# Second layer's depthwise convolution: one channel block as diagonal products on TensorE, the other in halves on VectorE

**Profile.** How to read it: one execution, slowest core, us unless ns; L and a number is a source line. 1 busy time by engine, 2 the same in 40 slices (tenths; PEclk the granted TensorE clock), 3 DMA queues, 4 the chain that set the end, 5 groups by cost and what they waited for, 6 DMA issues and landing times.

```text
span 719.0 us, 20213 instructions
## 1 busy us (share of the span) xinstructions
PE 633.8 (88%) x9154; PEld 468.0 (65%) x9154; DVE 331.9 (46%) x519; ACT 268.5 (37%) x536; POOL 143.8 (20%) x125
## 2 busy tenths in 40 slices
PE   8976497883899997679999998889999999999997
PEld 5654495682799996465566555665599966555553
DVE  0495835730011110374777778769636752411311
ACT  0353232210323232125566665457644533111223
POOL 9101020013000001712445445600043200000000
PEclk9987678985999999599999999999999999999999
DMA  9200000008998870100000020100000070000001
GB/s 316 106 0 2 4 3 2 1 5 303 406 346 312 337 277 29 52 0 24 26 26 26 27 83 20 45 4 0 2 4 5 5 293 1 1 0 1 0 1 45
DMA packets 20229, 56.38 MB, mean 78 GB/s; under 512 B 4272, under 2 KB 13104, under 8 KB 15792
## 3 DMA queue, kind: packets, MB, share of 16 engines
q1 hardware_dynamic: 19376, 53.00, 20.1%
q0 software_dynamic: 768, 2.10, 0.9%
HBM read 49.57 MB, written 5.52 MB: 77 GB/s over the span
## 4 chain that ended last, share of the span: by engine, by line
PE 70%; DVE 15%; issue 4%; ACT 4%; DMA 3%; POOL 2%; SPq 2%; DVEq 0%; ACTq 0%; POOLq 0%
PE PS L1461 8%; PE PS L1429 6%; PE PS L1501 6%; PE PS L1418 6%; PE PS L1597 6%; PE PS L610 4%; PE PS L1627 3%; PE PS L568 3%; PE PS L1604 3%; PE PS L600 3%; PE PS L578 3%; PE PS L589 3%; PE PS L1310 2%; PE PS L1324 2%; PE PS L249 2%
## 5 line engine op out<-in xcount | busy, mean ns | idle before, releaser
L1461 PE MATMUL PS<-Y,arena 128*128 128x392 f32 x192 | 75.1, 521 | 3.9 <-ACT Y L1190 3.9
L1501 PEld LDWEIGHTS PS<-arena 64*49 64x49 f32 x3584 | 50.8, 124 | 36.6 <-issue 22.2
L1501 PE MATMUL PS<-arena 64*49 64x48 f32 (+2 forms) x3584 | 57.3, 213 | 10.3 <-DVE arena L1749 5.7
L1418 PE MATMUL PS<-arena 128*128 128x128 f32 x448 | 54.8, 283 | 4.0 <-DMA arena<-in_moe_b 3.4
L1418 PEld LDWEIGHTS PS<-arena 128*128 128x128 f32 x448 | 54.2, 199 | 5.6 <-DMA arena<-in_moe_b 4.0
L1744 DVE COPY_PREDICATED arena<-msk,PS 128x768 f32<-128x768 int32 x24 | 44.9, 1870 | 27.3 <-PE PS L1501 27.3
L1184 ACT ACTIVATE arena<-PS,arena 128x128 f32<-128x128 f32 x112 | 31.8, 369 | 64.9 <-PE PS L1418 64.9
L1122 POOL TENSOR_TENSOR arena<-arena 128x384 f32<-128x384 f32 (+1 forms) x32 | 37.7, 1179 | 83.2 <-PE PS L1501 79.5
L1429 PE MATMUL PS<-arena 128*128 128x256 f32 x224 | 50.5, 379 | 0.0
L1461 PEld LDWEIGHTS PS<-Y,arena 128*128 128x128 f32 x192 | 33.9, 192 | 23.9 <-ACT Y L1190 4.2
L392 POOL TENSOR_TENSOR arena<-arena,work 128x512 f32<-128x512 f32 x20 | 25.4, 1270 | 114.0 <-DVE work L700 114.0
(11 more groups left out here) (226 smaller groups left out, 1133.9 us busy)
## 6 DMA issues: line engine op xcount, KB each, us to landing
arena<-in_moe_w SPq DMA_DIRECT2D x28, 1024.0 KB, 6.3
arena<-in_qka_w SPq DMA_DIRECT2D x8, 384.0 KB, 3.0
arena<-in_patches SPq DMA_DIRECT2D x6, 392.0 KB, 5.7
arena<-in_ff_w SPq DMA_DIRECT2D x1, 2048.0 KB, 7.7
arena<-in_ffn_w SPq DMA_DIRECT2D x2, 1024.0 KB, 12.6
by_expert<-arena SPq DMA_DIRECT2D x1, 1792.0 KB, 11.2
arena<-in_moe_b SPq DMA_DIRECT2D x14, 128.0 KB, 7.4
arena<-by_expert SPq DMA_DIRECT2D x14, 128.0 KB, 5.8
```

Source lines behind the costliest of these rows:

```text
L1418: m = nc.tensor.matmul(PS[:, 4 + 2 * (j % 2) + f // 4, (f % 4) * P:(f % 4 + 1) * P], MW1[j % NW][:, k, f * P:(f + 1) * P], XT[:, j % 2, k] ...
L1461: m = nc.tensor.matmul(bank(i % 3), GW[g % 2][:, k, u // 2], half(Y[:, k], u % 2), start=(k == 0), stop=(k == KT - 1))
L1501: m = nc.tensor.matmul(o, K[r, b, :], v, start=True, stop=True)
```

**Old kernel.**

| | before |
|---|---|
| time, median of 3 runs | 722.4 us (719.88 to 723.09) |
| profiled execution, its own time | 720.78 us |
| its span in the trace | 719.0 us |
| TensorE (PE) busy | 633.8 us, 88% of the span |
| VectorE (DVE) busy | 331.9 us, 46% |
| ScalarE (ACT) busy | 268.5 us, 37% |
| GpSimd (POOL) busy | 143.8 us, 20% |
| mean granted clock of TensorE | 0.938 |
| chain that ended last, by engine | PE 70%, DVE 15%, issue 4%, ACT 4%, DMA 3%, POOL 2% |
| L1461 (projections) on that chain | 8% of the span |

**Task.**

```python
def _layernorm(x, axis=-1, eps=1e-05): ...
# second layer, on x = _layernorm(h)
h = rmsnorm(x, norm_in_w)
hc = jax.lax.conv_general_dilated(h.transpose(0, 2, 1), conv_w, (1,), [(KCONV - 1, 0)], ...,
                                  feature_group_count=D)      # KCONV = 4, D = 256, causal
h = jax.nn.silu((hc + conv_b[None, :, None]).transpose(0, 2, 1))
q = (h @ q_w).reshape(bsz, seq, H, DK)                        # H = 16 heads, DK = 64
k = (h @ k_w).reshape(bsz, seq, H, DK)
v = (h @ v_w).reshape(bsz, seq, H, DV)
alpha = jax.nn.sigmoid(h @ alpha_w + alpha_b).reshape(bsz, seq, H, DK)
...
```

**Patch.** The four taps of block 1 become four accumulating products with 128 x 128 matrices that hold the tap's weights on the diagonal (`TAP1`, made by GpSimd from the identity before the scatter of the routing); the bias moves into ScalarE's Silu, which reads the sums from PSUM. VectorE convolves block 0 alone, in halves, and writes the input of block 1 first. The 6 spins at the end of `ln_d` and the 40 after it are left out. The first pair's six pieces go in the order 0, 2, 4, 1, 3, 5, so that three use the first half of the tokens alone, and each waits for its own half.

```diff
--- before.py
+++ after.py
@@ -178,6 +178,7 @@
         NS1, TS1 = at(S0, BL * 4 * BL), at(S0 + 2500, BL * ROW)
         U1 = at(S0 + 8200, H1 * BP * T).rearrange("p (h b t) -> p h b t", h=H1, b=BP)
         D1 = at(S0, H1 * BP * DH).rearrange("p (h b v) -> p h b v", h=H1, b=BP)
+        TAP1 = at(32868, TAPS * P).rearrange("p (j n) -> p j n", j=TAPS)
         XP1 = at(S0, KT * B * 52).rearrange("p (k b t) -> p k b t", k=KT, b=B)
         big = B * TP
         NSET, BT = 4, B * T
@@ -268,7 +269,8 @@
                 for n in range(2):
                     pe.wait_ge(self.s["inverted"], self.v + n + 1)
                     self.spread_out(self.spread_bank + n, self.quarters[n]).then_inc(self.s["spread"], 1)
-                spin(6, 7)
+                if not self.twin:
+                    spin(6, 7)
 
             def spread_out(self, i, quarters):
 
@@ -854,6 +856,7 @@
                                       "turned", "res")]
         ln_d = Norm(H, X, "eps5", twin=True)
         cvw, conv1, silu1 = sem("conv1_in"), sem("conv1"), sem("silu1")
+        taps_ready, conv1_mm = sem("taps_ready"), sem("conv1_mm")
         b1_mm, b1_added, b1_kept, v1_mm, v1_kept = sem("beta1_mm"), sem("beta1_added"), sem("beta1_kept"), sem("v1_mm"), sem("v1_kept")
         g_mm, g_copied, g_kept, g_sum, ss_kept = [sem("g_" + x) for x in ("mm", "copied", "kept", "summed", "sums_kept")]
         lv_mm, lv_kept, lv_act, lv_moving, lv_keys, lv_ends = [
@@ -930,7 +933,8 @@
             gk = at_step(x, tau)
             return [(gk[0] + 2, gk[1] - 1)] if gk is not None and gk[1] and gk[0] + 2 < FT else []
 
-        piece = {(0, _u): _u for _u in range(6)}
+        FIRST = (0, 2, 4, 1, 3, 5)
+        piece = {(0, _u): _i for _i, _u in enumerate(FIRST)}
         for _tau in range(N_STEPS):
             for _x in range(2):
                 for _p in pieces(_x, _tau):
@@ -1083,6 +1087,10 @@
             delta0.pool_clear(pool)
             delta0.pool_apply(pool)
 
+            for j in range(TAPS):
+                nc.gpsimd.tensor_tensor(TAP1[:, j], c("ident"), pcol("conv_w", TAPS + j).broadcast_to([P, P]),
+                                        ALU.mult).then_inc(taps_ready, 1)
+
             pool.wait_ge(sc_step, N_ROUTE)
             pool.wait_ge(cleared, 16)
             for b in range(BP):
@@ -1124,7 +1132,7 @@
                 e0, e1 = eb[:, :, :, 0, q - 1], eb[:, :, :, 1, q - 1]
                 nc.gpsimd.tensor_tensor(e1, e1, e0, ALU.mult).then_inc(lv_ends, 1)
 
-            pool.wait_ge(silu1, 2)
+            pool.wait_ge(silu1, 4)
             for tau in range(N_STEPS):
                 for x in range(2):
                     if at_step(x, tau) is not None:
@@ -1185,9 +1193,11 @@
                                          ACT.Gelu, bias=MB1[j % NW][:, f:f + 1]).then_inc(gelu, 1)
             table_ahead(ACT.Sqrt)
             ln_d.act(act)
-            for k in range(KT):
-                act.wait_ge(conv1, 4 * (k + 1))
-                nc.scalar.activation(Y[:, k, :, 0:T], Y[:, k, :, 0:T], ACT.Silu).then_inc(silu1, 1)
+            for n in range(2):
+                act.wait_ge(conv1_mm, n + 1)
+                nc.scalar.activation(half(Y[:, 1], n), bank(4 + 3 * n), ACT.Silu, bias=pcol("conv_b", 1)).then_inc(silu1, 1)
+                act.wait_ge(conv1, TAPS * (n + 1))
+                nc.scalar.activation(half(Y[:, 0], n), half(Y[:, 0], n), ACT.Silu).then_inc(silu1, 1)
             act.wait_ge(Norm.s["done"], ln_d.vc + 2)
 
             def keep_value(u):
@@ -1230,7 +1240,7 @@
                         m = nc.scalar.activation(dst[o:o + 33, :, :, 33:T], src[o:o + 33, :, :, 16:32], ACT.Copy)
                 m.then_inc(lv_act, 1)
 
-            for u in range(6):
+            for u in FIRST:
                 keep_piece(0, u)
             for tau in range(N_STEPS):
                 for x in range(2):
@@ -1449,9 +1459,15 @@
                     m = nc.tensor.transpose(PS[:, 4 + b % 4, k * P:(k + 1) * P], YG[:, b, k * P:(k + 1) * P], c("ident"))
                 m.then_inc(y_turned, 1)
             ln_d.pe(pe, wait_half(moe_res, BP // 2, BP), 0, 0)
-            spin(40, 7)
-
-            pe.wait_ge(silu1, 2)
+            pe.wait_ge(taps_ready, TAPS)
+            for n in range(2):
+                pe.wait_ge(cvw, (2, 4)[n])
+                for j in range(TAPS):
+                    m = nc.tensor.matmul(bank(4 + 3 * n), TAP1[:, j], XP1[:, 1, HB * n:HB * n + HB, j:j + T],
+                                         start=(j == 0), stop=(j == TAPS - 1))
+                m.then_inc(conv1_mm, 1)
+            pe.wait_ge(cvw, 5)
+
             def project(g, u):
                 i = piece[g, u]
                 pe.wait_ge(g_loaded[g % 2], 16 * (g // 2 + 1))
@@ -1501,7 +1517,8 @@
                             m = nc.tensor.matmul(o, K[r, b, :], v, start=True, stop=True)
                 m.then_inc(lv_mm, 1)
 
-            for u in range(6):
+            for u in FIRST:
+                pe.wait_ge(silu1, 2 + 2 * (u % 2))
                 project(0, u)
             def value(u):
                 b, n = u // 2, u % 2
@@ -1714,14 +1731,21 @@
                 dve.wait_ge(Norm.twin_rooted, n + 1)
                 nc.vector.reciprocal(ln_d.twin_quarters[n], ln_d.twin_quarters[n]).then_inc(Norm.twin_inverted, 1)
             ln_d.dve_invert(dve)
-            for n in range(2):
+            def conv1_in(n, k):
                 dve.wait_ge(Norm.twin_spread, n + 1)
-                for k in range(KT):
-                    nc.vector.scalar_tensor_tensor(XP1[:, k, HB * n:HB * n + HB, 3:52], half(XC[:, k], n),
-                                                   pcol("norm_in", k), bank(n), ALU.mult, ALU.mult).then_inc(cvw, 1)
-            dve.wait_ge(cvw, 5)
-            for k in range(KT):
-                conv(dve, Y[:, k, :, 0:T], XP1[:, k], "conv_w", TAPS * k, pcol("conv_b", k), conv1, 4 * k)
+                nc.vector.scalar_tensor_tensor(XP1[:, k, HB * n:HB * n + HB, 3:52], half(XC[:, k], n),
+                                               pcol("norm_in", k), bank(n), ALU.mult, ALU.mult).then_inc(cvw, 1)
+
+            def conv1_first(n):
+                dve.wait_ge(cvw, 3 + 2 * n)
+                conv(dve, half(Y[:, 0], n), XP1[:, 0, HB * n:HB * n + HB], "conv_w", 0, pcol("conv_b", 0), conv1, TAPS * n)
+
+            conv1_in(0, 1)
+            conv1_in(0, 0)
+            conv1_in(1, 1)
+            conv1_first(0)
+            conv1_in(1, 0)
+            conv1_first(1)
             for n in range(2):
                 nc.vector.tensor_tensor(half(X, n), half(XC, n), over(ln_d.spread(dve, n), KT),
                                         ALU.mult).then_inc(Norm.s["done"], 1)
```

**Forecast.** VectorE was taken to bound the kernel where the change acts, TensorE after it. Projections starting 3.7 us earlier plus 2.0 us from full clock sum to 5.7 us, giving 716.7 us, range 714.0 to 719.6.

**Outcome.** New time over old: 0.991, so faster.

The changed kernel takes 716.08 us (median, 713.76 to 719.64) against 722.37 us before; the ratio is 0.991, with a 95% interval of 0.9882 to 0.9939. Timed again later beside other runs of the kernel before, it was 0.9886 (0.9845 to 0.9927). The kernel before under a second name gave 0.9985 (0.996 to 1.001) against itself, which is how far two equal kernels stand apart here.

A forecast was written before the change was run, and what follows sets the result against it.

The forecast's parts named there:

- The sum: Over the convolution and first projections: 3.7 us from the earlier start plus 2.0 us from full clock, 5.7 us in all.
- Earlier start: At the first projections: diagonal products take 5.2 us and end at about 314.9, so projections start 3.7 us earlier.
- The clock: At the first six projection pieces: TensorE busy without a gap, so full clock, 7.9 us instead of 9.9, 2.0 us more.
- TensorE is the limit after the change: In the convolution: TensorE replaces VectorE as the limit, its diagonal products ending at about 314.9, VectorE done at about 313.9.
- A term that was too small, off the path: VectorE's convolution of half of block 0: 1.95 us, a quarter of 7.8, done at about 313.9 and off the path.
- The stage behind: After the projections: bound by TensorE, 19.0 of 20 us busy, inputs move with it, so the gain should reach the end.
- The way to a slower kernel: Clock halves without the spins: diagonal products 10.5 us, projections 15.7 us, kernel about 730 us; slower had chance 0.04.

**Why the prediction was right.**

It had forecast a kernel 5.7 us faster, 716.7 us. The measured one is 716.08 us against 722.37, a ratio of 0.991 (0.9882 to 0.9939).

- **The main cause.** Before, VectorE's convolution of both blocks, each tap over the whole block, held up TensorE, which idled 3.91 us; now half of the taps are products on TensorE and the projections start on half of the tokens. From VectorE's first convolution input to TensorE's first product behind the six projection pieces it took 20.64 us. After, it takes 15.05 us, 5.59 us less, and both numbers came again within 0.01 us in a second profile. The sum had 5.7.
- **Earlier start.** It had said that the diagonal products would take 5.2 us and that the projections would start 3.7 us earlier. They took 5.30 us on the chain of waits, and the projections start 7.22 us after the first input instead of 10.85, so 3.63 us earlier.
- **The clock.** It had put 2.0 us on full clock for the projections, because TensorE would no longer idle. They took 7.90 us against 9.86, so 1.96, but not all of it is the clock. In the kernel before, with 32 more spins in the gap, the idle time fell from 3.91 to 0.42 us, the granted clock stayed at 1.00, the projections went from 9.86 to 8.17 us and the stretch to 18.95 us. So 1.7 us are the clock, and the idling was its cause; the other 0.3 us come without a change of clock, where the projections follow the diagonal products without a gap. The forecast's 2.0 was a little more than the clock's own part.
- **TensorE is the limit after the change.** 40 spins (products whose results are not used) put back ahead of the diagonal products made the stretch 19.39 us, 4.34 longer. With the other channel block on TensorE too, it was 20.32 us and the kernel 722.0 us, about the time before.
- **Which part pays.** The prediction did not split the gain. Halves on VectorE alone, with no product on TensorE and its buffers moved, made 16.58 us, 4.06 of the 5.59. The diagonal products with all projections held until the last Silu (ScalarE's activation of the convolution) made 16.43 us, 4.21 of it. The two overlap: each alone lets TensorE start earlier and at a higher clock, and only both together give 15.05.
- **A term that was too small, off the path.** It had put VectorE's half of a block at 1.95 us, a quarter of 7.8. It took 2.45 (0.49 and 1.96), since halving the columns of a tap took it only from 1.06 to about 0.65 us. VectorE's first tap also took 0.34 us longer because it ran beside GpSimd's clearing of a buffer. Its last tap ended 7.4 us after the first input instead of 6.1, still in time for the fourth projection. In the version with both blocks on VectorE the same term was on the path and cost the 1.9 us by which that forecast missed.
- **The stage behind, and some luck.** It had said that the gain would reach the end. In medians it does: 6.3 us, where 5.6 lie in its interval. The two first profiles alone would have misled: 3.65 us of their difference arose before the change acts, and the 32 small products of the second layer's beta, far behind it, took 2.3 us of it back. For beta this is chance: two profiles of the kernel before have its products at 3.9 and 7.0 us. For the early start it is not settled. That the median came within 0.6 us of the forecast is partly luck: in the other versions the gain of the whole kernel (from its ratio) and that of this stretch stand up to 3.7 us apart, from 3.0 us too little (a quarter of the convolution on TensorE) to 3.7 us too much (before with 32 more spins).
- **The way to a slower kernel** was a clock that halves without the spins. It stayed at 1.00, as real products had taken their place.

What stays open: four versions shortened this stretch, the one ahead, or both, by a further 0.7 to 2.3 us in all, and none is shown to be faster than the changed kernel: their ratios are 0.9908 to 0.9952, where the changed kernel has 0.991 and, timed again, 0.9886. The one with only a quarter of the convolution on TensorE had a stretch of 14.18 us and a ratio of 0.9952 (0.9926 to 0.9978), with a mean granted clock of 0.932 to 0.935 in nine of eleven executions, against 0.943 or more in six of the changed kernel's eight; which stage loses the clock was not found. In the same way, before with more spins gained 0.75% (0.35 to 1.15) where its stretch explains 0.23%, and its interval overlaps the changed kernel's. That the change shortens this stretch by 5.6 us is shown; how much of the whole kernel's 6.3 us stems from it is known only to within some 2 to 4 us.

**What to carry to other kernels.**

When an engine is to be relieved, work out how long the relieving one has until its own next product: with one block on TensorE the stretch gained 5.6 us, with both only 0.3 us. Work that fills an idle gap with something useful also keeps TensorE's clock up, which was 1.7 of the 5.6 us here; leave the dummy products out at the same time, since they now cost their full time (0.11 us each). Compare the stretch that the edit touches, over two profiles, before reading anything from the spans.

**What the runs showed of the hardware.**

- A tensor_scalar on VectorE (SBUF to SBUF, f32) does not finish while GpSimd clears SBUF. A convolution tap of 0.49 us became 0.83, 2.37 and 10.44 us as more of the 10.55 us clearing lay beside it, and each time it ended 0.22 us after the clearing. The scalar_tensor_tensor of the same engine with one operand in PSUM, beside the same clearing, kept its 0.53 us, and two reciprocals from SBUF to SBUF (98 columns) kept their 1.55 us. With the clearing shortened to 6.50 us the tap was back at 0.48 us. The Trainium skill ("VectorE: DVE Perf Modes", section "Mode 2×_2P — use both read ports for one tensor") says that a tensor_scalar reads its single SBUF input through both read ports, and that PSUM operands exclude this. The tensor_scalar and the scalar_tensor_tensor here do differ in that; but no run here looks at the ports or shows which of them the clearing uses.
- Idling lowers TensorE's clock for what follows, and the fall can come after the work has begun. In the kernel before, the granted clock was 1.00 through 3.91 us of idling and 0.8 us of the projections, 0.50 from there to 322.7 us, and 1.00 again: 9.86 us, against 8.17 after 0.42 us of idling. With 7.39 us of idling the clock fell within it, and the projections began at 0.50 and took 9.62 us. The 8 products of the norm's mean ahead of the convolution began at 0.50 and took 4.21 us after the waits for the gather, and 2.80 with spins (products whose results are not used) in those waits. The Trainium skill ("TensorE: Matmul & The Clock Gate", section "HAM oscillation — how this bites in real kernels") tells of the same: waits for data between groups of products make the next group start at half rate. The traces agree in the last two places; in the kernel before the group started at full rate and lost it 0.8 us later.
- Products with few columns can lose the full clock while TensorE is busy. The route scores ahead of the experts (8 columns, 32 instructions) began at 1.00 behind a wait of 0.41 us, and in the kernel before the clock fell to 0.50 two microseconds into them; in the changed kernel it held until they had ended: 5.53 and 3.74 us. The beta products (16 columns) ran back to back at 0.50, 0.57 and 0.93 in three profiles, two of them of one kernel, and took 3.9 to 7.0 us. TensorE had waited 1.1 and 1.7 us in the few microseconds ahead of them, so the fall there may have come from the waits; but 7 us of them without a gap did not bring the full clock back, as the wide projections did.
- An f32 tap on VectorE with two SBUF operands took 1.06 us for 784 columns and about 0.65 for 392, so roughly 0.25 us of it does not shrink with the columns.
